# Places behind the last slice's recurrence, a split output projection, a three-deep norm stage and experts' numbers read in fours

## What was changed

In the first layer `place()` moves on VectorE from ahead of parts 1 to 3 of the last slice's recurrence to behind them. The output projection of the state-space layer is done as a split product: its weights are scaled and split with the other ones (twice the bytes in `wo`), ScalarE copies `yz` to its high part and VectorE subtracts for the low part. The gather and norm stage is three slices deep: slice b = k-1 has its norm's end, slice c = k-2 the time steps and routing. TensorE reads experts' numbers four at a time, without the bounds check, in both mixtures.

```diff
@@ layer0, VectorE
                     if has(a):
                         route(a)
                         gate_min(a)
-                    if a == G:
-                        place()
                     if has(c):
                         core(c, 1)
...
                     if has(c):
                         core(c, 3)
                         advance(c, NC0 - 1)
+                    if a == G:
+                        place()
                     scale_out(split_of(k, 1))
@@ layer0, splitting the weights
-                    w = MLP if n < NT else MP_IN
-                    act.activation(s_out[:, 0:w], s_raw[:, 0:w], ACT.Copy).then_inc(ph["high"], 1)
+                    if n >= NT:
+                        done(act, "s_wo", n - NT)
+                    act.activation(s_out[:, 0:MLP], s_raw[:, 0:MLP], ACT.Copy).then_inc(ph["high"], 1)
...
-                    split_kept(dve, n - 1)
-                    dve.tensor_scalar(s_out[:, 2 * MP_IN:2 * MP_IN + MP_OUT].bitcast(F32), s_raw[:, MP_IN:MP_VEC],
+                    dve.tensor_scalar(s_raw[:, MP_IN:MP_VEC], s_raw[:, MP_IN:MP_VEC],
                                       s_raw[:, MP_VEC + 6:MP_VEC + 7], 0.5, ALU.mult, ALU.mult).then_inc(ph["s_wo"], 1)
@@ both mixtures, TensorE (here the first)
-                        if has(k + 1):
-                            _, v = nc.values_load_multi_w_load_instructions(disp["expert"][0:1, k + 1:k + 2],
-                                                                           engines=(mybir.EngineType.PE,), min_val=0, max_val=E0 - 1)
-                            expert[k + 1] = v[0]
+                        if has(k + 1) and (k + 1) % EL == 0:
+                            n = min(EL, NB - k - 1)
+                            _, v = nc.values_load_multi_w_load_instructions(disp["expert"][0:1, k + 1:k + 1 + n],
+                                                                           engines=(mybir.EngineType.PE,), min_val=0, max_val=E0 - 1,
+                                                                           skip_runtime_bounds_check_because=IN_TABLE)
+                            expert.update({k + 1 + i: v[i] for i in range(n)})
@@ gather and norm stage: beats, and for an example ScalarE and GpSimd
-        BEATS = range(G + 2)
-        SCATTER = {NS + 2: (0, 5), NS + 3: (5, 10), NS + 4: (10, NG)}
+        BEATS = range(G + 3)
+        SCATTER = {NS + 3: (0, 5), NS + 4: (5, 10), NS + 5: (10, NG)}
...
-                    a, c = k, k - 1
-                    if has(c):
-                        done(act, "hm", c, KD)
-                        done(act, "bc_ps", c - 1)
-                        done(act, "f_kept", c - 1, 32)
-                        act.activation(f_hi[:], hm[:], ACT.Copy).then_inc(ph["f_hi"], 1)
+                    a, b, c = k, k - 1, k - 2
...
+                    if has(b):
+                        done(act, "var", b)
+                        done(act, "hm", b - 1, KD)
+                        done(act, "xn", b - 1)
+                        act.activation(ln[:, 0, :], bank[:, 2, :], ACT.Ln, bias=small[:], scale=1.0 + 1e-5).then_inc(ph["rr_ln"], 1)
+                        act.activation(ln[:, 1, :], bank[:, 2, :], ACT.Ln, bias=col("eps5")).then_inc(ph["ln_out"], 1)
...
-                    if has(c):
-                        done(pl, "xn", c)
-                        done(pl, "xc", c)
-                        pl.tensor_tensor(acc[:, c % RA], acc[:, c % RA], xn[:, c % 2], ALU.add).then_inc(ph["base"], 1)
                     if has(a + 1):
                         gather(a + 1)
+                    if has(b):
+                        done(pl, "xn", b)
+                        done(pl, "xc", b)
+                        pl.tensor_tensor(acc[:, b % RA], acc[:, b % RA], xn[:, b % 2], ALU.add).then_inc(ph["base"], 1)
@@ state space: TensorE, ScalarE, VectorE
                 def project_out(g):
-                    done(pe, "yz", g)
+                    done(pe, "y_lo", g)
...
-                        i = pe.matmul(bank[:, OUT + m, :], wo[:, g % R, m * P:(m + 1) * P], yz[:, g % 2],
-                                      start=t == 0, stop=t == LAST)
+                        a = m * P
+                        i = mm3(pe, bank[:, OUT + m, :], (wo[:, g % R, a:a + P], wo[:, g % R, MP_OUT + a:MP_OUT + a + P]),
+                                (y_hi[:], y_lo[:]), t == 0, t == LAST)
...
+                def output_high(g):
+                    done(act, "yz", g)
+                    done(act, "out", g - 1)
+                    act.activation(y_hi[:], yz[:, g % 2], ACT.Copy).then_inc(ph["y_hi"], 1)
...
                     if has(k):
                         convolve(k)
+                    if has(k - 4):
+                        output_high(k - 4)
+                    if has(k):
                         gate(k)
...
+                def output_low(g):
+                    done(dve, "y_hi", g)
+                    done(dve, "out", g - 1)
+                    dve.tensor_tensor(y_lo[:], yz[:, g % 2], y_hi[:].bitcast(F32), ALU.subtract).then_inc(ph["y_lo"], 1)
...
                     if has(k):
                         convolve(k)
+                    if has(k - 4):
+                        output_low(k - 4)
+                    if has(k):
                         gate(k)
                         silu(k)
```

More of the change, by code:

```diff
@@ L229 @@
 PLACE_OPS = 30
+IN_TABLE = "places() counts the experts whose rows have ended, from 0 on, and takes the least of that and the last expert"
 def layer0(nc, pool, bank, xT, gla_w, gla_wo, ffn0, m_dram, ffn_dram, wi_dram, wo_dram, acc_dram, moe0, moe1, down_drams, rows_dram,
@@ L1532, in routed @@
         def routed(k):
-            return (k - 1) // NS - 1 if k > 1 and (k - 1) % NS == 0 else None
-        BEATS = range(G + 2)
-        SCATTER = {NS + 2: (0, 5), NS + 3: (5, 10), NS + 4: (10, NG)}
+            return (k - 2) // NS - 1 if k > 2 and (k - 2) % NS == 0 else None
+        BEATS = range(G + 3)
+        SCATTER = {NS + 3: (0, 5), NS + 4: (5, 10), NS + 5: (10, NG)}
         with nc.Block(no_gpsimd_drain=True) as block:
@@ L1636, in turn @@
                     done(pe, "b_tok", c - 1)
-                    if routed(c + 1) is not None:
-                        done(pe, "place", routed(c + 1), PLACE_OPS)
+                    if routed(c + 2) is not None:
+                        done(pe, "place", routed(c + 2), PLACE_OPS)
                     for j in range(NJ):
@@ L1677, in _ @@
                         rows_turned(a)
+                    if has(c):
+                        project(c)
                     if has(c - 1):
                         tokens(c - 1)
-                    if has(c):
-                        project(c)
                     if has(a):
@@ L1713, in _ @@
                         act.activation(ez, absz, ACT.Exp, scale=-1.0).then_inc(ph["ez"], 1)
+                    if has(b):
[4 more added lines that the diff above has]
+                        act.activation(ln[:, 1, :], bank[:, 2, :], ACT.Ln, bias=col("eps5")).then_inc(ph["ln_out"], 1)
+                    if has(c):
+                        done(act, "u", c)
+                        act.activation(lnu, u, ACT.Ln).then_inc(ph["lnu"], 1)
+                    if has(b):
+                        done(act, "ln_out", b)
+                        act.activation(ln[:, 1, :], ln[:, 1, :], ACT.Exp, scale=-0.5).then_inc(ph["rstd"], 1)
+                        done(act, "rr_ln", b)
+                        act.activation(ln[:, 0, :], ln[:, 0, :], ACT.Exp, scale=-0.5).then_inc(ph["rr"], 1)
+                    if has(c):
+                        done(act, "lnu", c)
+                        done(act, "a_out", c - 1, 48)
+                        act.activation(ru, lnu, ACT.Exp, scale=-1.0).then_inc(ph["ru"], 1)
                         done(act, "shifted", c)
@@ L1721, in _ @@
                         i.then_inc(ph["tok"], 1)
+                    if has(c):
+                        done(act, "bc_ps", c)
+                        act.activation(b_feat[:], bank[:, 4, :], ACT.Copy).then_inc(ph["b_feat"], 1)
+                        act.activation(st["c_feat"][:, c * TS:(c + 1) * TS], bank[:, 5, :], ACT.Copy).then_inc(ph["c_feat"], 1)
+                    if has(b):
+                        done(act, "hm", b, KD)
+                        done(act, "bc_ps", b - 1)
+                        done(act, "f_kept", b - 1, 32)
+                        act.activation(f_hi[:], hm[:], ACT.Copy).then_inc(ph["f_hi"], 1)
                     if has(a):
@@ L1726, in _ @@
                     if has(c):
[L1727 to L1743, removed]
                         done(act, "xt", c)
@@ L1752, in _ @@
                         done(act, "ends", c)
-                        act.activation(absz, a_log, ACT.Exp).then_inc(ph["ea"], 1)
+                        act.activation(ru, a_log, ACT.Exp).then_inc(ph["ea"], 1)
                         done(act, "rest", c)
@@ L1771, in _ @@
                 for k in BEATS:
-                    a, c = k, k - 1
```

(85 more changed lines are left out.)

74 lines of the change are left out of this document (30 added, 44 removed).

## The computation

```python
# first layer, attention: per chunk of 64 tokens
b = cumsum(g); qe = q * exp(b)
A = einsum(qe, k * exp(-b)) * mask
o = einsum(qe, S) + einsum(A, v)
S = exp(bl) * S + einsum(k * exp(bl - b), v)
...
x = x + o; h2 = rmsnorm(x); x = x + silu(h2 @ w_gate) * (h2 @ w_up) @ w_down
# routing: two experts of E for each token
combine = zeros((T, E)).at[arange(T)[:, None], idx].add(w)
y = einsum('td,te->td', o, combine)
# second layer, state space: every head
h = dA * h + B_t * x_t
y_t = h . C_t + D * x_t
...
y = rms(y) * silu(z); out = y @ out_proj_w.T     # 3072 -> 256
```

## Where the time went without the edit

| | before |
|---|---|
| median of three runs | 3339.96 us (3331.82 to 3345.58) |
| profiled execution | 3332.65 us, span 3330.9 us, granted clock 0.896 |
| TensorE busy | 2789.8 us (84%) |
| VectorE / ScalarE / GpSimd busy | 67% / 60% / 55% |
| stretch 2000 to 3000 us (state space): TensorE, VectorE, ScalarE, GpSimd busy | 987.9, 825.3, 811.0, 887.6 us, granted clock 1.00 |
| stretch 704 to 745 us (end of first layer's attention): TensorE, VectorE, GpSimd | 16.5, 4.7, 30.9 us, granted clock 0.50 |
| stretch 1200 to 1256 us (gather and norm stage): TensorE, VectorE, ScalarE | 34.2, 34.9, 28.2 us, granted clock 0.68 |
| GpSimd's masked decays (L2567), whole run | busy 464.3 us, idle ahead of them 165.5 us, ended by ScalarE |

### Its profile

One profiled execution on the slowest core, in us unless ns is written; L12 is line 12 of the kernel. 1 busy time (PEld: TensorE's weight loads), 2 busy tenths in 40 slices (PEclk: granted clock), 3 DMA queues, 4 the chain that ended last, 5 costly groups with the idle time before them and its releaser, 6 DMA issues. The chain is left out here.

```text
span 3330.9 us, 55765 instructions
## 1 busy us (share of the span) xinstructions
PE 2789.8 (84%) x16782; PEld 2073.3 (62%) x16782; DVE 2215.2 (67%) x5095; ACT 2001.9 (60%) x4382; POOL 1835.2 (55%) x1452
## 2 busy tenths in 40 slices
PE   3799999948399466367739999999999999999998
PEld 2466666626299244256627777777777777777775
DVE  2466666644466367534528888888778888888876
ACT  3444554403355354434428888888888888888886
POOL 2312222144000435231138989899898988989887
PEclk8799999968699666678759999999999999999999
DMA  5345554435533733444557666666676666656563
GB/s 140 101 157 177 178 176 159 162 140 192 156 121 118 242 114 127 127 130 137 167 156 221 185 186 192 185 199 183 203 191 189 193 186 196 182 189 197 174 193 106
DMA packets 312582, 559.94 MB, mean 168 GB/s; under 512 B 46934, under 2 KB 162038, under 8 KB 311798
## 3 DMA queue, kind: packets, MB, share of 16 engines
q1 hardware_dynamic: 300006, 522.81, 51.7%
q0 software_dynamic: 12288, 33.57, 3.1%
HBM read 439.50 MB, written 120.90 MB: 168 GB/s over the span
## 5 line engine op out<-in xcount | busy, mean ns | idle before, releaser
L2567 POOL TENSOR_TENSOR mm<-mt,cb 128x1024 f32<-128x1024 f32 x192 | 464.3, 2418 | 165.5 <-ACT mt L2526 165.5
L2509 ACT ACTIVATE mt<-a_wide,a_tok 128x128 f32<-128x128 f32 x1536 | 485.6, 388 | 6.6 <-POOL mm L2567 6.6
L2653 DVE SCALAR_TENSOR_TENSOR cv<-bank,taps,cv 128x509 f32<-128x509 f32 (+2 forms) x576 | 429.4, 746 | 13.6
L2444 PE MATMUL bank<-yz,wo 128*128 128x512 f32 x768 | 363.0, 595 | 0.0
L59 PE MATMUL bank<-f,wi 128*128 128x512 f32 x768 | 321.2, 418 | 13.7 <-DMA wi<-ssm_wi_split 13.7
L60 PE MATMUL bank<-f,wi 128*128 128x512 f32 x768 | 304.5, 397 | 0.0
L61 PE MATMUL bank<-f,wi 128*128 128x512 f32 x768 | 304.5, 397 | 0.0
L2588 POOL TENSOR_TENSOR yz<-y,zs 128x512 f32<-128x512 f32 x192 | 245.3, 1278 | 15.1
L2584 POOL TENSOR_TENSOR y<-t 128x512 f32<-128x512 f32 x192 | 246.2, 1282 | 2.3 <-DVE t L2700 2.3
L2598 POOL TENSOR_TENSOR y<-y,ys 128x512 f32<-128x512 f32 x184 | 234.1, 1272 | 2.0 <-ACT ys L2522 1.6
L1766 POOL DMA_INDIRECT fr_ring<-expert_scratch,disp_place x64 | 66.3, 1035 | 299.4 <-POOLq L79 267.6
(11 more groups left out here) (449 smaller groups left out, 7508.7 us busy)
## 6 DMA issues: line engine op xcount, KB each, us to landing
wi<-ssm_wi_split SPq DMA_DIRECT2D x192, 512.0 KB
a_wide<-a_scratch SPq DMA_DIRECT2D x192, 512.0 KB
l_fw<-ffn_split SPq DMA_DIRECT2D x72, 768.0 KB
ea<-ea_scratch SPq DMA_DIRECT2D x384, 128.0 KB, 3.2
wo<-ssm_wo_scaled SPq DMA_DIRECT2D x192, 128.0 KB, 3.2
ssm_wi_split<-l_s_out SPq DMA_DIRECT2D x24, 512.0 KB
sorted_scratch<-fr_zeros SPq DMA_DIRECT2D x4, 3072.0 KB
ey_x<-sorted_scratch SPq DMA_DIRECT2D x96, 128.0 KB
```

Of the source, the lines that this page charges most:

```text
L2444: i = pe.matmul(bank[:, OUT + m, :], wo[:, g % R, m * P:(m + 1) * P], yz[:, g % 2], start=t == 0, stop=t == LAST)
L2509: i = act.activation(mt[:, h, chunk(j)], a_wide[:, g % R, h, chunk(j)], ACT.Relu, bias=a_tok[:, s * NJ + j, 2 * t + h:2 * t + h + 1], scal ...
L2567: pl.tensor_tensor(mm[:], mt[:], cb[:, s * NJ:(s + 1) * NJ, :].rearrange("p j t -> p (j t)") .unsqueeze(1).broadcast_to([P, 2, TS]), ALU.m ...
L2653: dve.scalar_tensor_tensor(cv[:, a:TS], bank[:, X, 0:TS - a], taps[:, t, k:k + 1], cv[:, a:TS], ALU.mult, ALU.add).then_inc(ph["tap"], 1)
```

## Forecast, written ahead of the run

It took the recurrence as bound by a two-step ring of engines, not TensorE alone, and the norm stage by a chain of waits. Gains of 31 + 20 + 30 + 8 = 89 us led to 3250 us, range 3190 to 3300.

## Timing with the edit

Change in run time: -2.8%.

The changed kernel took 3245.32 us (median of 8 runs, 3240.36 to 3255.89) against 3339.53 us before (8 runs): a ratio of 0.9723, 95% interval 0.9705 to 0.9741, 94 us less. The profiled execution's span is 3236.6 us against 3330.9 us, 94.3 us less, so the two traces can be laid side by side, mark by mark.

What follows compares the result with a forecast made beforehand.

Steps and rivals of the forecast that it cites:

- Recurrence: Second layer's recurrence: the split output projection saves TensorE 61 us over 192 steps, of which half, 31 us, is counted.
- a ring of waits over two steps: Recurrence: projection over ScalarE, VectorE, GpSimd back to TensorE spans two steps with one output projection, so half is counted.
- The added subtraction lies in slack: Recurrence, VectorE: the subtraction added for the split product falls into slack of 1.2 us.
- The added copy lies in a wait of ScalarE: Recurrence, ScalarE: the added copy falls into its wait of 0.56 us for the gate projection.
- First layer's end: Last slice, first layer: with the recurrence ahead of the places it no longer meets GpSimd's scatters; 20 of some 45 us.
- Norm stage: Combine-and-norm stage: three-deep staging brings a slice from 30.5 to about 25 us, with one more beat; 30 us in all.
- the earlier gathers: Norm stage: gathers start earlier, so the stage's gain is rounded up from 25 to 30 us.
- Experts' numbers in fours: Mixtures: loading experts' numbers in fours removes TensorE gaps of 0.15 us in part of the blocks; 8 us.
- The weight split is neutral: First layer: the changed weight split neither gains nor costs time.

## Review

### Why the prediction was right, and where a term was off

The forecast was 3250 us (3190 to 3300), and 3245.32 us was measured: 94 us faster, where the sum gave 89. Its terms held unequally, and two of its statements did not hold: the size of the norm stage and the neutral weight split.

- **Recurrence: 31 us forecast, half of what TensorE alone would give.** Measured: 27.0 us between the traces before and after; with the plain float32 projection put back, 24.3 us. The forecast took 0.32 us a step off TensorE, 61 us over 192 steps, by six starts 0.23 us apart; the projection really went from 1.72 to 1.49 us, 0.23 us a step, 44 us. So 0.55 to 0.61 of TensorE's saving came through, and not half of a larger one: the two errors partly cancelled, and that the term is only 4 us off is in part luck. The reason given was a ring of waits over two steps through ScalarE, VectorE, GpSimd and TensorE, which contains one output projection. That ScalarE's work is in it is shown: with its 0.6 us square left out, and TensorE's work unchanged, the recurrence took 1494.3 us and not 1520.4. That it spans just two steps is not shown; the changed kernel's steps alternating between 8.02 and 7.66 us fit it.
- **The added subtraction lies in slack.** Right. Without VectorE's subtraction the recurrence took 1517.8 us instead of 1520.4. VectorE's wait for ScalarE's first convolution term fell from 129.7 to 10.1 us in the 1000 us from 2000 to 3000 us, so the slack is nearly used up.
- **The added copy lies in a wait of ScalarE.** Not shown. The copy takes 0.63 us a step, the wait for the gate projection was 0.56 us, and it is gone in the changed kernel. No run leaves the copy alone out, and since 0.6 us less on ScalarE gave 26 us, it may cost something.
- **First layer's end: 20 us forecast.** Measured: with the places put back ahead 17 us more in total (3256.24 us; ratio to before 0.9773 against 0.9723). The reason held too: with GpSimd's scatters started only behind the recurrence, the last mask came 14.2 us after the places instead of 46 us. Much of the stop is not saved but moved, as VectorE now stands for 20.8 us in the feed-forward: the last attention sum came 31 us sooner than before (752.2 against 783.4 us), the layer's end 11 us sooner (848.0 against 858.9 us), and that end scatters by some 11 us (847.9 to 859.4 us) between kernels with the same first layer. The 17 us carry that scatter.
- **Norm stage: 30 us forecast, mis-sized.** This term failed. A slice was put at 25 us and the earlier gathers at 5 us; measured, a beat is 20.4 us, close to VectorE's own 18.9 us, and the stage is 49 us shorter between the traces. With the stage put back two deep it takes 265.2 us and not 215.0. With the depth kept and the gathers behind GpSimd's sum it takes 239.6 us: with the stage three deep the gathers' order is 25 us, not 5, as ScalarE then waits 49.1 us in total for gathered rows, against 2.7 us in the changed kernel. TensorE's granted clock rose with the depth, from 0.69 to 0.77; what of the remaining 26 us comes by it is open.
- **Experts' numbers in fours: 8 us forecast.** From first to last block the first mixture went from 166.6 to 165.2 us and the second from 241.4 to 236.3 us, 6.5 us together. No run isolates this part; kernels that load the same way show 231.4 to 239.1 us for the second mixture, so its size is uncertain by some microseconds.
- **The weight split is neutral.** This did not hold inside the first layer. In six kernels with the new split the seventh slice's attention sum starts at 660.4 to 665.0 us; with the old split it starts at 657.9 us (kernel before) and 657.6 us (the changed kernel with the plain projection and the old split put back). That is some 3 to 7 us, which the forecast put at nothing. At the layer's end no loss can be told apart from the scatter: the last feed-forward sum starts at 848.5 us with the old split put back, at 848.0 in the changed kernel.

The main cause of the 94 us is the gather and norm stage, 49 us of it between the traces, and 58 us by the medians' ratios when it is put back (0.9897 against 0.9723): the chain of one slice was laid over its neighbours until VectorE was nearly full, and the next gathers were no longer issued behind a sum that waits for VectorE (25 us of it, with the stage three deep). The recurrence gives 27 us and the first layer's end 11 us. The excess over the sum came from the stage whose term was too small; the terms of the recurrence and of the experts' numbers came out 4 and 1.5 us too large, and that of the first layer's end 3 us by the total with the places put back, 9 us between the two traces.

### What to carry to other kernels

An engine that is busy 99% of a stretch may still share the pace with a ring of waits over others: find the wait that ends just in time, and credit only a part of what the shortened work saves. Here half was credited, and 24 to 27 of TensorE's 44 us came through. In a stage bound by a chain of waits, look at what the new order lets start earlier on every queue; an issuing engine that waits for a sum ahead of its gathers delays them all, and that cost 25 us once the stage was three deep. A move that clears a stop in one place is worth what reaches the stage's end: here 31 us at the attention sum were 11 us at the layer's end.

### What was not expected of the hardware

While GpSimd issued indirect scatters in bursts (32 of them 1.27 us apart before the change), VectorE, ScalarE and TensorE stood for 12 to 23 us at a time with no releaser named ("remote" or "issue"), and what stood was the work of that moment: the recurrence when the scatters ran beside it, the feed-forward when they ran later (20.8 us in the changed kernel). The waits reach up to some microseconds past the last scatter of a burst. Late scatters freed the recurrence, so the link to the scatters is shown. How they do it is not. The fetching of instructions by DMA is a candidate. The page Runtime: NRT & Kernel Launch of the Trainium skill, section Instruction fetch mechanics, says that each engine's instructions are refilled in blocks of 16 KiB through DMA. The profile before agrees with the size on one of its two instruction queues (146 packets and 2.39 MB); the other moved 142 packets and 1.16 MB, some 8 KB each. No run here shows a late one.

VectorE's subtraction with both inputs in SBUF and GpSimd's product slow each other: the product takes 1.63 us beside it and 1.29 us without, the subtraction 0.68 us at the least and 1.03 us at the median. The page SBUF — State Buffer of the Trainium skill, section Who interferes with whom, says that a VectorE instruction with two inputs in SBUF contends with a GpSimd instruction that reads SBUF; the two medians agree. Without ScalarE's square the product still took 1.63 us while the subtraction's median fell to 0.71 us, so most of the loss can lie on one side. With the subtraction left out, the 192 steps took 1517.8 us and not 1520.4: it cost next to nothing here.
